# Router logits of four batches: made between scores and the weighing of values, in place of between outputs and values

### What is the reference?

```python
x = x + xattn(layernorm(x), ctx, ctx, Wq, bq, Wk, bk, Wv, bv, rel_emb)
hidden = layernorm(x)
logits = jnp.einsum('bsd,ed->bse', hidden, gate_w)      # 256 -> 16, for each token
scores = jax.nn.softmax(logits, axis=-1).transpose(0, 2, 1)
topk_w, topk_idx = jax.lax.top_k(scores, cap)
...                                                     # experts on the chosen tokens
out = x + experts + shared
```

### Which lines change?

TensorE makes the logits between the scores and the weighing of values, in the bank quarter where they were. There the bank was last used by the group 2 of the previous batch's probabilities, so the wait ahead of the logits is for that copy (`pT_done[2]`), and the wait for the logits' own copy (`lg_done`) moves from the group 2 of the probabilities to group 0, the next to write the bank. ScalarE copies the logits ahead of the outputs instead of behind the values. The last turns are as they were.

```diff
--- before.py
+++ after.py
@@ -441,14 +441,14 @@
                 if g < 2:
 
                     wait(pe, pT_done[g + 2], b)
+                    if g == 0 and s % 4 == 2 and at_least(b, 6):
+                        pe.wait_ge(lg_done, (b - 2) // 4)
                 elif g == 2:
 
                     if below(b, B - 1):
                         pe.wait_ge(v1_done, b + 2)
                     else:
                         pe.wait_ge(pT_done[0], B)
-                    if s % 4 == 2 and at_least(b, 6):
-                        pe.wait_ge(lg_done, (b - 2) // 4)
                 else:
 
                     if at_least(b, 1):
@@ -497,8 +497,10 @@
 
                 pe.wait_ge(x2T_done, b + 1)
 
-                pe.wait_ge(pT_done[0], b + 4 if below(b, B - 3) else B)
-                if not below(b, B - 3):
+                if below(b, B - 3):
+                    pe.wait_ge(pT_done[2], b + 3)
+                else:
+                    pe.wait_ge(pT_done[0], B)
                     pe.wait_ge(pT_done[2], B)
                 if isinstance(b, int) and b == 3:
                     pe.wait_ge(gate_ld, 16)
@@ -517,6 +519,8 @@
                     transposes(b + 2, s + 2)
                 if live(b + 1):
                     scores(b + 1, s + 1)
+                if s % 4 == 2 and live(b - 3) and below(b, B):
+                    logits(b - 3)
                 if live(b - 1):
                     weigh_values(b - 1, s - 1)
                 if live(b):
@@ -526,8 +530,6 @@
                     project_q(b + 2, s + 2)
                 if live(b - 1):
                     outputs_back(b - 1, s - 1)
-                if s % 4 == 2 and live(b - 3) and below(b, B):
-                    logits(b - 3)
                 if live(b + 1):
                     project_v(b + 1, s + 1)
                 if live(b + 3):
@@ -595,7 +597,6 @@
 
             def logits_out(b):
                 act.wait_ge(lgp_done, b // 4 + 1 if isinstance(b, int) else (b - 3) // 4 + 1)
-                act.wait_ge(v_done, b + 5 if below(b, B - 4) else B)
                 if at_least(b, 4):
                     act.wait_ge(lg_st, 16 * (b // 4 if isinstance(b, int) else (b - 3) // 4))
                 act.activation(lg[:, :], lg_ps, ACT.Copy).then_inc(lg_done, 1)
@@ -655,6 +656,8 @@
                 if isinstance(b, int) and -2 <= b < 0:
                     negate_bias(2 * b + 4)
                     negate_bias(2 * b + 5)
+                if s % 4 == 2 and live(b - 3):
+                    logits_out(b - 3)
                 if live(b - 1):
                     outputs(b - 1, s - 1)
                 if live(b):
@@ -668,8 +671,6 @@
                     weights_hi(wv_hi, wv_in, wv_ld)
                 if live(b + 1):
                     values(b + 1, s + 1)
-                if s % 4 == 2 and live(b - 3):
-                    logits_out(b - 3)
                 if live(b - 2):
                     rows(b - 2, s - 2)
                 if live(b):
```

### Where does the old version spend its time?

How to read it: one execution, slowest core, us unless ns; L and a number is a source line. 1 busy time by engine, 2 the same in 40 slices (tenths; PEclk the granted TensorE clock), 3 DMA queues, 4 the chain that set the end, 5 groups by cost and what they waited for, 6 DMA issues and landing times.

```text
span 2644.7 us, 64630 instructions
## 1 busy us (share of the span) xinstructions
PE 2614.6 (99%) x22036; PEld 2320.6 (88%) x22036; DVE 1771.3 (67%) x6667; ACT 1508.2 (57%) x3339; POOL 1436.2 (54%) x1561
## 2 busy tenths in 40 slices
PE   8999999999999999999999999999999999999998
PEld 7888888888888888888888888888888888888887
DVE  8999999999999976764444455545554555455553
ACT  7899999999999984333333333333333333333332
POOL 6777777777777740000000156666666666666664
PEclk9999999999999999999999999999999999999999
DMA  4333333333333324222222244444444444444443
GB/s 127 96 92 91 93 93 95 90 95 92 96 92 97 102 72 155 96 96 96 95 94 92 72 108 85 74 85 85 88 75 82 84 88 76 82 85 83 86 62 41
DMA packets 197403, 237.20 MB, mean 90 GB/s; under 512 B 20977, under 2 KB 167793, under 8 KB 196977
## 3 DMA queue, kind: packets, MB, share of 16 engines
q1 hardware_dynamic: 146848, 165.35, 20.2%
q0 software_dynamic: 49152, 67.14, 16.0%
q10 hardware_dynamic: 1104, 0.79, 0.1%
HBM read 130.44 MB, written 102.76 MB: 88 GB/s over the span
## 4 chain that ended last, share of the span: by engine, by line
PE 95%; DVE 3%; issue 1%; POOL 0%; DMA 0%; ACT 0%; SPq 0%; DVEq 0%; ACTq 0%
PE bank L1146 40%; PE high L1167 21%; PE high L459 8%; PE bank L435 5%; PE low L481 4%; PE low L399 4%; PE high L470 3%; PE low L413 3%; PE low L1131 2%; PE high L493 2%; DVE sc L781 1%; PE low L390 1%; PE low L424 1%; PE high L507 1%; POOL out L1090 0%
## 5 line engine op out<-in xcount | busy, mean ns | idle before, releaser
L1146 PE MATMUL bank<-xhi,whi 128*128 128x512 f32 x1536 | 605.2, 394 | 0.0
L1146 PE MATMUL bank<-xhi,wlo 128*128 128x512 f32 x1536 | 598.3, 390 | 0.0
L1146 PE MATMUL bank<-xlo,whi 128*128 128x512 f32 x1536 | 597.9, 389 | 0.0
L1090 POOL DMA_INDIRECT out<-yo,idx x256 | 422.5, 1650 | 296.5 <-DVE yo L1445 205.9
L1070 POOL DMA_INDIRECT inp<-normed_rows,idx x256 | 279.8, 1093 | 427.9 <-DVE xlo L1406 315.0
L1256 ACT ACTIVATE nbias<-bank 128x512 f32<-128x512 f32 x384 | 228.9, 596 | 439.1 <-PE bank L1146 439.1
L781 DVE CUSTOM_DVE_ANT_0 sc<-bank,nbias 128x128 f32<-128x128 f32 x2048 | 452.0, 286 | 13.5 <-PE bank L435 12.6
L1262 ACT ACTIVATE hhi<-nbias 128x512 fp32r<-128x512 f32 x384 | 242.9, 632 | 363.5 <-DVE nbias L1420 363.4
L1427 DVE TENSOR_TENSOR hlo<-nbias,hhi 128x512 fp32r<-128x512 f32 x384 | 265.9, 692 | 270.8 <-ACT hhi L1262 270.8
L1167 PE MATMUL high<-whi,hlo 128*128 128x256 f32 x1520 | 430.1, 283 | 0.0
L1167 PE MATMUL high<-wlo,hhi 128*128 128x256 f32 x1520 | 430.1, 283 | 0.0
(11 more groups left out here) (123 smaller groups left out, 4573.3 us busy)
## 6 DMA issues: line engine op xcount, KB each, us to landing
xt<-in_x SPq DMA_DIRECT2D x128, 128.0 KB, 2.2
ct<-in_ctx SPq DMA_DIRECT2D x64, 256.0 KB, 3.1
x_rows<-x SPq DMA_DIRECT2D x128, 128.0 KB, 2.7
normed_rows<-x SPq DMA_DIRECT2D x128, 128.0 KB, 1.7
normed_rows_transposed<-x2T SPq DMA_DIRECT2D x128, 128.0 KB, 1.8
inp<-normed_rows_transposed SPq DMA_DIRECT2D x32, 512.0 KB, 5.3
res<-x_rows SPq DMA_DIRECT2D x32, 512.0 KB, 4.9
out<-yo SPq DMA_DIRECT2D x32, 512.0 KB, 3.3
```

Source lines behind the costliest of these rows:

```text
L1090: pool.indirect_dma_start(out=out_rows, in_=yo[q % 2][:, r, :], in_offset=None, out_offset=bass.IndirectOffsetOnAxis(ap=idx_e[es][:, q * R ...
L1146: last = pe.matmul(bank[:, :], w[k][ws][:, c * F + f * P:c * F + (f + 1) * P], x[s][:, c, :], start=m == 0, stop=m == len(parts) - 1)
```

### How fast was the old version?

| what | value |
|---|---|
| time, median of 3 | 2647.34 us (2647.06 to 2647.58) |
| profiled execution | 2646.57 us |
| its span | 2644.7 us |
| mean granted clock of TensorE | 0.997 |
| PE / DVE / ACT / POOL busy, whole span | 99% / 67% / 57% / 54% |
| PE on the chain that ended last | 95% |
| PE waiting for another engine, 100 to 900 us | 0.6 us, 3 times, for DVE (L459 behind `att`) |
| logits: matmul records (L507) | 512, at 73.2 to 994.5 us |
| logits: copies by ACT (L601) | 32, 273 ns each (271 to 279) |
| ACT idle, 100 to 900 us, before the copy of the values (L593) | 11.0 us, 27 times |
| ACT idle, 100 to 900 us, before the copy of the rows (L609) | 36.8 us |

### Faster or slower?

The kernel needs nearly the same time, 0.23% less.

| | before | after |
|---|---|---|
| time, median of 13 runs | 2647.34 us (2646.99 to 2648.47) | 2641.51 us (2640.26 to 2642.43) |
| span of the profiled execution | 2644.7 us | 2640.3 us |
| start of the last logits | 994.08 us | 989.21 us |

The ratio is 0.9977, with a 95% interval of 0.9969 to 0.9986. The last logits, whose place in `last_batches` did not change, start 4.9 us earlier and the span ends 4.4 us earlier, so the gain lies in the first phase and the second one is as long as it was. The two profiled executions lie 4.5 us apart (2646.57 and 2642.07 us), the medians 5.8 us; the after runs are spread over 2.2 us.

The account below looks back on a forecast made before the run. TensorE was taken to bound the first phase; logits costing 0.45 to 0.50 us instead of 0.75 shorten each of 31 turns by 0.25 to 0.35 us, likeliest 9.6 us in all, giving 2637.8 us, range 2634.5 to 2644.0.

Parts of the forecast that it names:

- 0.37 us of the logits' price in their old place: Weight loads around the old logits: 0.17 us idle ahead and 0.20 behind, read as the price of changing column width.
- forecast 0.25 to 0.35: Turn with logits on TensorE: predicted to get shorter by 0.25 to 0.35 us in the new place.
- The forecast's own terms: Logits on TensorE: 0.57 + 0.18 = 0.75 us in the old place, about 0.45 to 0.50 us in the new.
- the likeliest gain of 9.6 us in 31 turns: First phase: the single most likely total saving, 9.6 us, within 8 to 11 us over 31 turns.
- the first, that TensorE bounds the first phase: First phase, 100 to 900 us: TensorE sets the pace, having waited only 0.6 us for another engine.
- The new waits that the forecast went through: ScalarE's copies of group 2, queries' input and logits, and its outputs: predicted to be met, logits copied by about 399.8 us.
- The feared waits: TensorE ahead of outputs or values: ScalarE's outputs and both groups' copies might come 0.3 us late each time.
- The strongest way to the other side: Late ScalarE makes TensorE wait, say, 0.45 us in each of 31 turns: about 2652 us; slower by over 0.2%, chance 0.04.
- 31 turns give 8 to 11 us: First phase: the shortening of 0.25 to 0.35 us per turn with logits, taken over 31 turns, saves 8 to 11 us.

### Why the time fell by 5.8 us and not by 9.5

**The main cause of the gain: two changes of shape less on TensorE. Forecast, and right.** The forecast took 0.37 us of the logits' price in their old place to be idle time of the weight loads, where TensorE goes from matmuls over 128 columns to ones over 32 and back, and expected it to go, because the weighing of values, the new neighbour, also writes 32 columns. The turn with logits fell from 7.94 to 7.62 us, by 0.32, inside the forecast 0.25 to 0.35. The forecast's own terms (0.75 us in the old place, 0.45 to 0.50 in the new) give only 0.25 to 0.30, so the upper end and the likeliest gain of 9.6 us in 31 turns had no working behind them; measured, the logits cost 0.43 us in the new place. The idle time of 4.5 and 5.4 us (in 800 us) around the old logits is gone, and the increases elsewhere on the weight loads (20.7 to 24.3 us ahead of the scores, 23.3 to 25.0 ahead of the transposes of probabilities) are waits for VectorE, told below. That it is the shape and not the place was shown in the old place: with four matmuls over all 128 columns instead of the logits, both stretches vanished and the turn took 8.08 us, which is the 7.19 us of a turn without logits plus the 0.89 of those matmuls. "Key Properties" in the Trainium skill's page "TensorEngine Tiling (Array Packing)" states that a change of the tiling mode drains TensorE; the trace agrees as far as idle weight loads show a drain: they stand idle 0.17 to 0.33 us at each change of shape, and between two of the same only where TensorE waits for VectorE.

**What was not seen: 0.18 us of the 0.32 came back two turns later. The step that failed is the first, that TensorE bounds the first phase because it waited only 0.6 us in 800 for another engine.** The new waits that the forecast went through were all for ScalarE's copies; none was for VectorE. Of four turns one already took 7.29 us instead of 7.19, a wait for VectorE's keys too short to be listed. VectorE waited only 8.6 us for the scores in the same 800 us, 0.3 us in four turns, which is about what the change takes away. With this slack used up, VectorE's statistics come later against the scores, by 0.27 us in the turn behind the logits and by 0.18 us in the one behind that (medians), and so do GpSimd's subtractions of the maximum, which stand behind these statistics in its program. VectorE's second normalisation is held by a subtraction that runs, and grew from 748 to 815 ns in the mean. The keys start 1.77 us behind its end, and the scores two turns after the logits start 0.10 us behind the end of the keys: 7.47 us in place of 7.29. Four turns fell from 29.71 to 29.55 us in the mean, 0.16 us or about 5 us in 31.

**Shown by taking the hold away.** With GpSimd's subtractions cut to half of the keys, the normalisation took 468 ns, the 7.47 us turned into 7.19, and the kernel with the logits in the new place took 2630.34 us; the kernel with them in the old place, cut in the same way, took 2639.98. The 9.6 us between them are what the forecast expected of TensorE alone (0.32 us times 31 is 9.9, and the mean of four turns fell by 0.32 as well, from 29.52 to 29.20). The cut made the kernel with the old place faster too, by 6.4 us, so the hold had a price there already. Without the cut, the shorter turn made it about 4 us dearer: 5.8 us between the two places in place of 9.6.

**The feared waits did not come, as forecast.** In the changed kernel ScalarE copies the logits at 397.33 us and the outputs from 397.61, and TensorE starts the transposes behind them at 397.48 us with the same 0.20 us of idle weight loads as before; the idle time ahead of ScalarE's copy of the values (11.0 us in 800 before, none listed after) took up the move. The strongest way to the other side, late copies by ScalarE and about 2652 us, did not happen. What was missed there is that the engine to fear was VectorE, with GpSimd behind it.

**The number.** Forecast 2637.8 us in a range of 2634.5 to 2644.0, measured 2641.51. The term "31 turns give 8 to 11 us" lacks the 0.18 us that the scores wait; with it, 31 x (0.32 - 0.18) gives 4.3 us, and 31 x 0.16 by the mean of the turns 5.0, against 5.8 by the medians, 4.5 between the two profiled executions, and a spread of 2 us between runs; the rest stays open. That the time still fell inside the range is in part luck: its upper end, a gain of only 3.3 us, was not worked out from any wait for VectorE.

**A mistake on the way.** The first theory for what was given back was that VectorE simply had too much work. Taking 0.14 us off it in each turn, by making the statistics over half of the features, made the kernel slower, 2650.14 us with the logits in the new place and 2661.59 in the old. The earlier statistics moved GpSimd's subtractions so that the normalisation no longer got in between the two (1.22 us instead of 0.60 in the turn behind the logits). Beside the keys TensorE then also waited for the outputs that VectorE makes behind the normalisation (35.4 us of idle weight loads ahead of the transposes that need them, in 800 us, against 25.0 in the changed kernel). It is the position of the subtractions that counts, not the sum of VectorE's work alone.

### What carries over to other kernels?

Put matmuls of one tile shape next to each other: at each change of shape the weight loads stood idle 0.17 to 0.33 us here although nothing was waited for, and the two changes that were saved (0.17 and 0.20 us of idle time) shortened the turn by 0.32 us. Look for it in the idle time ahead of the weight loads: TensorE's matmuls count as 99% busy before and after. When the engine that sets the pace gets faster, look at how much idle time the next engine has in the same turns before you multiply the saving; 0.3 us in four turns of VectorE was all there was, and an instruction of one shape whose length varies from turn to turn (0.41 to 1.08 us) is a sign that even this is not free. A short list of waits does not show that an engine sets the pace alone: here turns of 7.29 us beside ones of 7.19 us told of a wait that was not listed. Follow a saving for as many turns as the loop has in flight, since it came back at the scores two turns later and not where it was made.

### What did the runs show that was not expected?

- Less work on VectorE (statistics over half of the features) made the kernel slower, by 9 us in the new place (2650.14 against 2641.51) and 15 us in the old (2661.59 against 2646.58), because it moved GpSimd's instructions against VectorE's.
- Two 1.04 us instructions of GpSimd in a row left VectorE's normalisation a way in between them when it started 0.17 or 0.44 us ahead of the end of the first (medians; 0.41 and 0.60 us long), and none when it started 0.09 us ahead of it (1.22 us long, nearly all of the second one). GpSimd's two records overlap by 0.04 us, so these leads are rough.
- Halving GpSimd's subtractions made the kernel with the old place 6.4 us faster, although TensorE's listed waits for other engines were 0.6 us.
- With the logits of one batch of four only, four records in one group of 32 columns cost the turn 0.40 us; all 16 in four groups cost it 0.43 us. Three quarters of the logits were all but free.
